# The first router's normalising, transposes and logits moved into the attention's loop, and the embedding's loads reordered

### Which function is being tuned?

```python
def _L0_attn_ref(x, Wq, Wk, Wv, Wo, bo):
    q = (x @ Wq).reshape(N, S, HEADS, HEAD_DIM).transpose(0, 2, 1, 3)      # k, v alike
    ...
    attn = softmax(q @ k.T / sqrt(HEAD_DIM) + causal)
    ...
    return out @ Wo + bo

def _L0_ffn_ref(x, rms_w, gate_w, W1, b1, W2, b2):
    ms = jnp.mean(x * x, axis=-1, keepdims=True)
    xn = x * jax.lax.rsqrt(ms + EPS) * rms_w
    logits = jnp.einsum('btd,ed->bte', xn, gate_w)
    scores = jax.nn.softmax(logits, axis=-1)
    top1_idx = jnp.argmax(scores, axis=-1)
    top1_score = jnp.max(scores, axis=-1)
    out = jnp.zeros_like(xn)
    for e in range(E):
        h = jax.nn.silu(jnp.einsum('btd,df->btf', xn, W1[e]) + b1[e])
        ye = jnp.einsum('btf,fd->btd', h, W2[e]) + b2[e]
        out = jnp.where((top1_idx == e)[..., None], ye, out)
    return out * top1_score[..., None]
```

### What does the change do?

The router's block now only chooses (`choose_top1`). Its work on each tile is part of the attention's pipeline: VectorE aggregates the statistics (lag 5) and normalises (lag 6), GpSimd takes one inverse root for both normalisations (lag 5) and multiplies with `rms_w` (lag 6), TensorE transposes and makes the logits of the tile before (lag 7), as one more unit of `psP`, ScalarE copies both out, and the sync engine stores the rows. The separate mean square is gone. Every attention program is laid down as straight code for all tiles (`NT` as the last argument of `run`), and a table numbers the units. In the embedding the first patches are loaded ahead of everything, the embedding's weights follow in three parts with a semaphore each, then base, position and identity; the small loads (`weights`, `small`) are issued by the sync engine after all patches, no longer by ScalarE at tile 8, and TensorE and GpSimd wait for them at the attention's start.

```diff
--- before.py
+++ after.py
@@ -110,6 +110,7 @@
         identb = sb("identb", [128, 128], BF16)
         mhalf = sb("mhalf", [128, 1])
         moments = sb("moments", [128, NT, 6])
+        logits = sb("logits", [128, NT, E])
         epsilon = sb("epsilon", [128, 2])
         loaded = sem("loaded")
         passed = sem("passed")
@@ -141,13 +142,13 @@
             weights = attention_weights(g, c)
             split = Split(g, c)
             embed(g, small, weights, split)
-            attention(g, weights, split)
+            attention(g, weights, split, sparse[0], logits)
         with ExitStack() as outer:
             weights = mamba_weights(g, outer)
             with ExitStack() as c:
                 ffn = sparse[0]
                 ffn.allocate(c)
-                route_top1(g, ffn, weights)
+                choose_top1(g, ffn, weights, logits)
                 ffn.place(g)
                 ffn.experts(g)
             mamba(g, weights)
@@ -372,6 +373,9 @@
         pos = sb("pos", [128, D], c=c)
         psE = pb("psE", [128, 2, 512], c=c)
         patches_in = [sem(f"patches_in{s}", c) for s in range(NP)]
+        WPARTS = 3
+        wT_in = [sem(f"wT_in{j}", c) for j in range(WPARTS)]
+        span = KP // WPARTS
         mhalf_set = sem("mhalf_set", c)
         base_done = sem("base_done", c)
         embedded = sem("embedded", c)
@@ -381,35 +385,45 @@
 
         @block.sync
         def _(sp):
-            sp.dma_start(wT[:, :, :], a["tok_WT"].rearrange("(c p) d -> p c d", p=128)).then_inc(loaded, 16)
-            sp.dma_start(base[0:TT, :], a["cls_or_b"]).then_inc(loaded, 16)
-            sp.dma_start(pos[0:TT, :], a["pos"]).then_inc(loaded, 16)
-            sp.dma_start(ident[:, :], a["ident"]).then_inc(loaded, 16)
+            rows = a["tok_WT"].rearrange("(c p) d -> p c d", p=128)
 
             def load(i, k):
                 reused(sp, embedded, i, NP)
                 sp.dma_start(patches[:, k, :, :], a["patchesT"][:, i, :, :]).then_inc(patches_in[k], 16)
+                if isinstance(i, int) and i == 0:
+                    for j in range(WPARTS):
+                        at = slice(j * span, (j + 1) * span)
+                        sp.dma_start(wT[:, at, :], rows[:, at, :]).then_inc(wT_in[j], 16)
+                    sp.dma_start(base[0:TT, :], a["cls_or_b"]).then_inc(loaded, 16)
+                    sp.dma_start(pos[0:TT, :], a["pos"]).then_inc(loaded, 16)
+                    sp.dma_start(ident[:, :], a["ident"]).then_inc(loaded, 16)
             run(sp, NT, NP, [(0, load)])
+            weights.issue(sp)
+            small.issue(sp)
 
         @block.tensor
         def _(pe):
-            pe.wait_ge(loaded, 64)
-
             def project(i, k):
                 pe.wait_ge(patches_in[k], (i - k) * (16 // NP) + 16)
                 reused(pe, h_done, i, 2)
                 for kc in range(KP):
+                    if isinstance(i, int) and i == 0 and kc % span == 0:
+                        pe.wait_ge(wT_in[kc // span], 16)
                     mm = nc.tensor.matmul(psE[0:TT, k % 2, 0:D], patches[:, k, kc, :], wT[:, kc, :],
                                           start=kc == 0, stop=kc == KP - 1)
                 mm.then_inc(embedded, 1)
-            run(pe, NT, NP, [(0, project), (3, lambda i, k: ln.turn(pe, i, k))])
+            def turn(i, k):
+                if isinstance(i, int) and i == 0:
+                    pe.wait_ge(loaded, 48)
+                ln.turn(pe, i, k)
+            run(pe, NT, NP, [(0, project), (3, turn)])
 
         @block.vector
         def _(dve):
             nc.vector.memset(g["mhalf"][:, :], -0.5).then_inc(mhalf_set, 1)
             nc.vector.memset(g["epsilon"][:, 0:1], 1e-5).then_inc(mhalf_set, 1)
             nc.vector.memset(g["epsilon"][:, 1:2], 1e-6).then_inc(mhalf_set, 1)
-            dve.wait_ge(loaded, 64)
+            dve.wait_ge(loaded, 48)
             nc.vector.tensor_tensor(base[0:TT, :], base[0:TT, :], pos[0:TT, :], ALU.add).then_inc(base_done, 1)
             dve.wait_ge(base_done, 1)
             nc.vector.tensor_copy(g["identb"][:, :], ident[:, :]).then_inc(base_done, 1)
@@ -434,9 +448,6 @@
                 if isinstance(i, int) and i < 2 * len(Split.NAMES) and i % 2 == 0:
                     act.wait_ge(embedded, i + 1)
                     raw.issue(act, i // 2, i // 2 + 1)
-                if isinstance(i, int) and i == 2 * len(Split.NAMES):
-                    weights.issue(act)
-                    small.issue(act)
 
             def matrices(i, k):
                 if isinstance(i, int) and i == SPLIT_AT:
@@ -450,7 +461,7 @@
     return Loads(g, "attn", c, [("bo", [TT, D], a["bo"]), ("mask_f32", [TT, 4 * TT], a["mask4"])])
 
 
-def attention(g, weights, split):
+def attention(g, weights, split, ffn, logits):
 
     nc, a, sb, pb, sem, h, xT, ident = (g[k] for k in ("nc", "a", "sb", "pb", "sem", "h", "xT", "ident"))
     identb = g["identb"]
@@ -492,16 +503,48 @@
         h_done = sem("attn_h_done", c)
         moments = Moments(g, c, "attn_moments")
         h_bias = sem("attn_h_bias", c)
+        rms_w, gate = (g["small"][n] for n in ("rms_w", "gate"))
+        NX, NR = 2, 3
+        mv = sb("attn_mv", [128, 2, 2], c=c)
+        ra = sb("attn_ra", [128, 2, 2], c=c)
+        xc = sb("attn_xc", [128, NX, D], c=c)
+        xr = sb("attn_xr", [128, NR, D], c=c)
+        xs = sb("attn_xs", [128, 2, KD, TT], c=c)
+        mv_done = sem("attn_mv_done", c)
+        ra_step = sem("attn_ra_step", c)
+        xc_done = sem("attn_xc_done", c)
+        xr_done = sem("attn_xr_done", c)
+        x_stored = [sem(f"route_x_stored{j}", c) for j in range(NR)]
         block = c.enter_context(nc.Block())
 
 
+        unit = {}
+        for t in range(NT + 8):
+            if 0 <= t - 2 < NT:
+                for n in range(2):
+                    unit["v", t - 2, n] = len(unit)
+            if 0 <= t - 7 < NT:
+                unit["r", t - 7] = len(unit)
+                if t - 7 == NT - 1:
+                    unit["r", NT] = len(unit)
+            if t < NT and t % 2 == 0:
+                for n in range(8):
+                    unit["qk", t, n] = len(unit)
+
         def v_unit(i, k, n):
-            if k % 2 == 0:
-                return i * 6 + 8 + n
-            return i * 6 + 12 + n - (8 if isinstance(i, int) and i == NT - 1 else 0)
+            return unit["v", i, n]
 
         def qk_unit(t, n):
-            return n if isinstance(t, int) and t == 0 else t * 6 - 2 + n
+            return unit["qk", t, n]
+
+        @block.sync
+        def _(sp):
+            def store_x(i, k):
+                sp.wait_ge(xr_done, i + 1)
+                sp.dma_start(ffn.rows_of(i), xr[0:TT, i % NR, :]).then_inc(x_stored[i % NR], 16)
+            run(sp, NT, U, [(0, store_x)], NT)
+            for k in range(NR):
+                sp.wait_ge(x_stored[k], 16 * len(range(k, NT, NR)))
 
         @block.gpsimd
         def _(pool):
@@ -509,19 +552,40 @@
                 if k % 2:
                     return
                 s = (k // 2) % 2
-                if not (isinstance(t, int) and t < 4):
-                    pool.wait_ge(proj_filled, t * 6 - 4)
+                if t >= 4:
+                    pool.wait_ge(proj_filled, max(unit["qk", t - 4, 7], unit["v", t - 3, 1]) + 1)
                 through(pool, t, g["passed"])
                 nc.gpsimd.tensor_copy(xh[:, s, :, :], xT[:, :, cols(t, 2)]).then_inc(xh_done, 2)
                 pool.wait_ge(xh_done, t + 2)
                 through(pool, t, g["passed"])
                 nc.gpsimd.tensor_tensor(xl[:, s, :, :], xT[:, :, cols(t, 2)], xh[:, s, :, :].bitcast(F32),
                                         ALU.subtract).then_inc(xl_done, 2)
-            run(pool, NT, U, [(0, split_pair)])
+
+            def inverse(i, k):
+
+                var, w, scale = mv[0:TT, i % 2, 1:2], ra[0:TT, i % 2, 0:1], ra[0:TT, i % 2, 1:2]
+                pool.wait_ge(mv_done, i + 1)
+                reused(pool, xc_done, i, 2)
+                nc.gpsimd.tensor_scalar(w, var, 1e-5, 1e-6, ALU.add, ALU.mult).then_inc(ra_step, 1)
+                pool.wait_ge(ra_step, 3 * i + 1)
+                nc.gpsimd.tensor_tensor(w, w, var, ALU.add).then_inc(ra_step, 1)
+                pool.wait_ge(ra_step, 3 * i + 2)
+                nc.gpsimd.tensor_tensor(scale, w, g["mhalf"][0:TT, :], ALU.pow).then_inc(ra_step, 1)
+
+            def weigh(i, k):
+                pool.wait_ge(xc_done, i + 1)
+                if i >= NR:
+                    pool.wait_ge(proj_filled, unit["r", i - NR] + 1)
+                    pool.wait_ge(x_stored[i % NR], 16 * (i // NR))
+                nc.gpsimd.tensor_tensor(xr[0:TT, i % NR, :], xc[0:TT, i % NX, :], rms_w[0:TT, :],
+                                        ALU.mult).then_inc(xr_done, 1)
+            g["small"].wait(pool)
+            run(pool, NT, U, [(0, split_pair), (5, inverse), (6, weigh)], NT)
 
         @block.tensor
         def _(pe):
             weights.wait(pe)
+            g["small"].wait(pe)
```

(160 more changed lines are left out.)

### What does the profiler show before the change?

One profiled execution on the slowest core, in us unless ns is written; L12 is line 12 of the kernel. 1 busy time (PEld: TensorE's weight loads), 2 busy tenths in 40 slices (PEclk: granted clock), 3 DMA queues, 4 the chain that ended last, 5 costly groups with the idle time before them and its releaser, 6 DMA issues. The chain is left out here.

```text
span 1625.5 us, 31292 instructions
## 1 busy us (share of the span) xinstructions
PE 1333.5 (82%) x10198; PEld 1182.4 (73%) x10198; DVE 945.2 (58%) x1516; ACT 790.5 (49%) x1558; POOL 450.4 (28%) x507
## 2 busy tenths in 40 slices
PE   7789999999995469998347888988863699999990
PEld 5578888888874469998335656666562599999990
DVE  3535566666574735555664667767557355555555
ACT  0224444444441148776354444444331477777770
POOL 1310000000003212221344657666420122222214
PEclk9889999999995579999568999989986699999995
DMA  7300000000002153432300000000010512241227
GB/s 238 102 1 2 1 1 1 1 0 0 0 1 75 42 195 133 158 94 81 83 0 1 1 0 1 1 1 1 1 47 16 188 37 94 93 148 38 90 88 183
DMA packets 44627, 91.01 MB, mean 56 GB/s; under 512 B 10748, under 2 KB 31001, under 8 KB 39944
## 3 DMA queue, kind: packets, MB, share of 16 engines
q1 hardware_dynamic: 32656, 66.46, 12.8%
q0 software_dynamic: 6720, 18.36, 3.6%
q10 hardware_dynamic: 5176, 5.24, 1.0%
HBM read 189.51 MB, written 16.60 MB: 127 GB/s over the span
## 5 line engine op out<-in xcount | busy, mean ns | idle before, releaser
L1878 PE MATMUL ffn_ps<-ffn_xbT,ffn_w 128*128 128x128 f32 x2240 | 266.6, 278 | 1.1 <-DMA ffn_bias<-in_b 1.1
L1878 PEld LDWEIGHTS ffn_ps<-ffn_xbT,ffn_w 128*128 128x128 f32 x2240 | 260.7, 195 | 1.5 <-issue 1.5
L1914 ACT ACTIVATE ffn_hid<-ffn_ps,ffn_bias 128x128 f32<-128x128 f32 x560 | 159.8, 369 | 90.9 <-PE ffn_ps L1878 90.9
L1944 DVE TENSOR_TENSOR ffn_hid_low<-ffn_hid,ffn_hid_high 128x1024 fp32r<-128x1024 f32 x70 | 85.8, 1225 | 202.8 <-ACT ffn_hid_high L1920 202.8
L1949 DVE TENSOR_TENSOR ffn_w_low<-ffn_w,ffn_w_high 128x2048 fp32r<-128x2048 f32 x70 | 160.5, 2293 | 38.3 <-ACT ffn_w_high L1926 38.3
L1891 PE MATMUL ffn_ps<-ffn_w_high,ffn_hid_high 128*128 128x256 f32 x560 | 166.6, 297 | 12.7 <-issue 6.7
L1786 POOL DMA_INDIRECT ffn_y_rows<-ffn_yb,ffn_target x70 | 69.3, 990 | 340.2 <-DVE ffn_yb L1938 340.2
L1891 PE MATMUL ffn_ps<-ffn_w_low,ffn_hid_high 128*128 128x256 f32 x560 | 159.9, 286 | 0.0
L1891 PE MATMUL ffn_ps<-ffn_w_high,ffn_hid_low 128*128 128x256 f32 x560 | 159.9, 285 | 0.0
L1926 ACT ACTIVATE ffn_w_high<-ffn_w 128x2048 fp32r<-128x2048 f32 x70 | 133.1, 1901 | 0.2 <-DMA ffn_w<-in_W 0.2
L1891 PEld LDWEIGHTS ffn_ps<-ffn_w_high,ffn_hid_high 128*128 128x128 f32 x560 | 108.9, 194 | 18.7 <-issue 18.7
(11 more groups left out here) (259 smaller groups left out, 3383.6 us busy)
## 6 DMA issues: line engine op xcount, KB each, us to landing
ffn_w<-in_W SPq DMA_DIRECT2D x140, 1024.0 KB
ffn_bias<-in_b SPq DMA_DIRECT2D x70, 128.0 KB
patches<-in_patchesT SPq DMA_DIRECT2D x22, 333.0 KB
ffn_yg<-ffn_y_rows SPq DMA_DIRECT2D x21, 288.0 KB, 5.3
ffn_x_rows<-xr SPq DMA_DIRECT2D x22, 111.0 KB
ffn_x_rows<-ln_xn SPq DMA_DIRECT2D x22, 111.0 KB
out<-h SPq DMA_DIRECT2D x7, 288.0 KB
ffn_xb<-ffn_x_rows,ffn_source POOLq DMA_INDIRECT x70, 2.9
```

Source lines behind the costliest of these rows:

```text
L1878: mm = nc.tensor.matmul(ps1[:, (s * NU + u) % 4, q * BLOCK:(q + 1) * BLOCK], w1[:, s, kc, f * 128:(f + 1) * 128], xbT[:, s, kc, :], start= ...
L1914: ins = nc.scalar.activation(hid[:, f, :], ps1[:, (s * NU + u) % 4, q * BLOCK:(q + 1) * BLOCK], ACT.Silu, bias=bias1[:, s, f:f + 1])
L1944: nc.vector.tensor_tensor(hidl[:, k % 2, :, :], hid[:, :, :], hidh[:, k % 2, :, :].bitcast(F32), ALU.subtract).then_inc(hid_low, 1)
```

### How fast was the old version?

| what | value |
|---|---|
| median of 3 runs | 1624.4 us (1622.17 to 1630.2) |
| the profiled execution: time, span | 1627.26 us, 1625.5 us |
| busy in the span: TensorE, VectorE, ScalarE, GpSimd | 1333.5, 945.2, 790.5, 450.4 us |
| mean granted clock of TensorE | 0.892 of full speed |
| router's logit matmuls (L853), first and last start | 510.6 and 548.1 us |
| router's copies of logits (L816), last start | 548.4 us |

### What did the forecast say?

It took TensorE to bound the attention (busy 197.89 of 200 us). Routing 50 - 18 - 7 - 2 = 23 us gained, embedding 9: 1624 - 23 - 9 = 1592 us, range 1577 to 1607.

### Faster or slower?

Faster: a run takes 2.7% less time than it did.

| | before | after |
|---|---|---|
| median | 1623.3 us (1620.1 to 1630.2, 4 runs) | 1580.1 us (1578.8 to 1585.1, 4 runs) |
| ratio to before | | 0.9734, interval 0.9701 to 0.9767 |
| span of the profiled execution | 1625.5 us | 1577.4 us |
| embedding: first and last matmul | 11.5, 87.1 us | 4.8, 71.2 us |
| attention: last output matmul | 500.0 us | 484.7 us |

The table's moments are starts in the two profiled executions. The changed kernel's lead grows by 15.9 us in the embedding, does not change over the whole attention (15.3 us at its last output product), grows by 36.7 us between there and the choosing, and falls by 6.8 us before the placing: 45.2 us at the placing's first matmul, and 46.0 us at the experts. The two medians differ by 43.2 us; the two profiled executions, from which the moments come, differ by 48.1 us.

What follows compares the result with a forecast made beforehand.

Steps and rivals of the forecast that it cites:

- both mechanisms: Router's own stage after the attention removed, net 23 us gained; embedding loads reordered and issued by the sync engine, net 9 us.
- the sign: Whole kernel: faster by over 0.5% given 0.9, within 0.5% 0.06, slower 0.04.
- The routing's price in the attention: On TensorE in the attention: 44 transposes cost 7 us, 88 logit passes about 9 to 13; together 16 to 20 us.
- Behind the last tile: After the attention's last tile: a chain from statistics through normalising and transposes to logits remains, about 7 us.
- a block start of 2: At the choosing: it keeps the start of a block of its own, some 2 us.
- The embedding: Embedding: moving ScalarE's issuing removes a 9.8 us TensorE wait, reordered loads save 3, late small loads cost perhaps 3; net 9 us.
- feared late arrival: Before the attention: the small loads now come late and TensorE wants them earlier, perhaps 3 us back.
- The reordered first loads: Start of the embedding: first patches and a third of the weights ahead shorten TensorE's 11.5 us wait by 3 us.
- The rival: Attention: shared-buffer coupling or instruction stalls cost 2.2 us in each of 22 tiles, 48 us, ending at 1640; slower given 0.04.

### Why was the prediction right, and where it was not?

**The main cause.** The kernel before ran the routing of 22 tiles as a stage of its own: 48.6 us from the attention's last output product to the first operation of the choosing, with TensorE busy for 27.0 us of it and a mean granted clock of 0.53. With the routing inside the attention that stretch is 11.9 us, and the attention did not get longer (from its first projection to its last output product 406.1 us before, 406.6 after). With the embedding left as it was, the routing's move alone took the kernel to 0.9823 of before, 29 us. The other part is the embedding, 15.9 us in the profiles and 14 us in the times, of which who issues the small loads makes 11.5 us. The change also drops the separate mean square; no run keeps the router as a stage of its own without it, so what a shorter chain alone would have saved is open.

The forecast of 1592 us (1577 to 1607) had both mechanisms and the sign. The measured 1580.1 us lies near the lower end of its range, because terms of its sum were mis-sized and two stretches were not in it. That it lies inside is in part luck: two losses that the forecast had missed or sized short, at the choosing and behind the last tile, took back about 10 us of gains that it had missed.

**The routing's price in the attention: forecast 16 to 20 us, measured about 4.** The forecast called the attention bound by TensorE, as it was busy 197.9 of 200 us, and charged 0.16 us for each transpose pass and 0.10 to 0.15 for each logit pass in all 22 tiles. The passes are cheap: a tile's two transpose rows and four logit rows occupy 0.56 us, not the 0.7 to 0.9 that the terms come to. And in every second step, the short ones in which no queries and keys are projected, TensorE was not the bound: it stood about 0.5 us waiting for the low parts of the attention's output, which VectorE makes, and of which the profile's idle column shows 0.35 because modelled ends of matmuls overlap the gap. One tile's routing fits there, so the short steps went from 12.81 to 12.84 us and only the seven long steps up to the last tile's paid, 0.58 us each, 4.2 us. Making the same matmuls twice proved it: the second copy cost 0.50 to 0.55 us in a short step and 0.59 us in a long one.

**The attention's end: not in the forecast, 3.5 us gained, cause open.** From the last tile's first row maxima on VectorE to its last output product it took 23.2 us before and 19.7 after, because the clock fell to the lower level inside that stretch before (0.50 from 490 to 495 us) and only behind it after. That the routing's matmuls in the gaps keep the clock up is a tempting reason, and the runs do not settle it. Without the routing the stretch took 23.2 us in both profiles. With it, it took 19.7 us in three, but 21.2 us in the one with the Mamba loads moved, whose attention is the same program, and 23.6 us with the routing's matmuls doubled. The Trainium skill ("TensorE: Matmul & The Clock Gate", "What's actually happening") has two clock levels set by recent activity; by that page's "The two states you'll see" an idle TensorE drops to 1.2 GHz. The rows at 0.50 and 1.00 agree with the two levels. What makes the fall come earlier or later within this thinning end stays open.

**Behind the last tile: forecast 7 us and a block start of 2, measured 11.9 to the choosing.** The chain through VectorE, GpSimd, TensorE and ScalarE was sized short: from the last output product to the last copy of logits it took 10.1 us, and the choosing began 1.7 us behind that.

**The choosing block: a term left out, 6.8 us lost.** The forecast took the choosing over as it was. But the block also issues 13 loads for the Mamba stage. Before, their 11 us on the sync engine lay under the routing. Now the choosing ends after 4 us and the block waits for the issuing: 13.0 us from choosing to placing instead of 6.2. Moved one block later, the same issue cost nothing noticeable, and the kernel took 1574.2 us. The Trainium skill ("DMA: Bandwidth & Descriptors", "Issuing engines are not separate DMA queues") says that spreading the issue over engines saves only sequencer time, "which is usually small relative to the DMA itself"; here that time, 0.31 to 2.21 us for one load, was what the block waited for.

**The embedding: forecast 9 us, measured 15.9 in the profiles and 14 in the times.** ScalarE issuing 22 small loads held up TensorE for 9.8 us, as the forecast read. The forecast left out what followed: the clock fell during that wait and stayed at the lower level for the tile behind it (mean 0.74 from 40 to 60 us), so that the thirteenth tile came 11.5 us late and not 9.8. With only this issue put back on ScalarE it came 11.1 us late and the kernel took 12 us more. The feared late arrival, put at 3 us, did not come: issued last, by the sync engine, the small loads did not lengthen the gap to the attention (6.8 us from the last embedding matmul to the first projection before, 6.9 after). The reordered first loads, also put at 3 us, brought 4.4 between these two profiles and 2.8 on the average of four profiles with them and three without.

**The rival, 48 us given back by coupling or by instruction loading,** did not come: no step of the attention grew by more than 0.6 us, and the straight code alone measured 1.0002.

The errors partly cancel: 12 to 16 us too much charged in the steps, 5 to 7 too little gained in the embedding and 3.5 at the attention's end, against some 7 us missed at the choosing and 3 behind the last tile. With the loss at the choosing removed the kernel took 1574.2 us, below the forecast's range.

### What carries over to other kernels?

A stage that is a chain between engines costs its length as long as it stands alone, and only its share of the bound engine once it joins a pipeline; take that share step by step, since a pipeline whose steps differ may be bound by TensorE in one kind and by a wait in the other. When a block gets shorter, look at what else ran under it: issues of loads, on the sync engine too, can then set its end. Price a wait of TensorE with the clock behind it, not by its length alone. And before a difference between two profiles is put down to an edit, see where in the program it begins: part of it may stand ahead of anything the edit touches.

### What did the hardware show that was not expected?

- One wait of TensorE of 9.9 us cost 11.1 us, and one of 9.8 us cost 11.5, since the clock still stood at the lower level for a stretch behind it.
- At full clock a logit row with 8 moving columns took 0.08 us (four from 274.92 to 275.24 us), where a row of the values with 512 took 0.23. With transposes and logits together the six rows of a tile took 0.56 us, and 0.59 us more when made twice.
- Issuing did not go by size: the first loads, of 512 KB, took the sync engine 0.41 to 0.49 us each, a later one of 111 KB 0.31 us, and the next of the same size 2.21 us. All of the later ones were issued with earlier transfers on their way; why they differ is not shown.
